# A state-space and feed-forward layer: a rebuilt prologue and layernorm sums, and the two dt products of a channel pair issued side by side

## The chip, the cores and the metric

The kernel runs on one core of one Trainium2 chip. The metric is the device time of one execution in microseconds, a median over runs. A core has five engines that run their own instruction streams and meet only at semaphores: TensorE (PE in the profile; PEld are its weight loads), VectorE (DVE), ScalarE (ACT), GpSimd (POOL) and SyncE (SP). Here SP loads weights and scan units, and POOL issues those transfers that add to what is already there, and most stores.

## The reference

A layer on x of 2 sequences x 1024 tokens x 1024 channels, all in 32-bit floats:

```python
xn = layernorm(x)
proj = xn @ W_in.T;  u, gate = proj[..., :2048], proj[..., 2048:]
u = silu(conv_b + causal convolution of u over 4 tokens)
ts, Bm, Cm = rms(split of u @ W_x.T into 64, 16, 16)
dt = softplus(ts @ W_dt.T + b_dt);  A = -exp(A_log)
for each token t:                      # state: 2048 channels x 16
    state = state * exp(dt_t * A) + (dt_t * u_t) * B_t
    y_t = sum over the 16 states of state * C_t
s = ((y + u * D) * silu(gate)) @ W_out.T
g = silu(gelu(xn @ inter_w + inter_b) @ output_w + output_b)
return x + s * g
```

## The kernel before

The 2048 tokens are cut into four chunks of 512 (`e`, `c`) for the dense parts and the layernorm, and into eight halves of 256 (`h`) for the scan. Channels lie on the 128 partitions: the 2048 scan channels are 16 tiles (`ch`), worked on in eight pairs (`i` or `j`, with `k` the tile of the pair). A scan *unit* is one channel tile of one half, so that a step `(h, i)` has two units, U0 and U1.

Each engine has its order written out by hand, as the loop over `h` and `i`. In a step TensorE goes through the weight tiles that `step_tiles` names, each eight products (16 records) into one of four accumulators `pm`, taken in turn: input tiles `x` of the next chunk, gate tiles `g`, feed-forward tiles `f`, and out products `out` of the half before, which go to `p_out` and need that half's units. An accumulator is free again once ScalarE has evicted it, at one of four points in its step (`evictions`). SP keeps four weight tiles loaded ahead, in TensorE's order, and its queue stops where a transfer has to wait.

VectorE does the scans: for each unit a first part (`scan_first`: four states' drive, two scans, a weighting) and the rest (`scan_rest`). ScalarE makes the decays that the scans need (`decays`, two buffers), four blocks to a unit. Between them lie the convolution of the next chunk (even halves), and the time steps of the next chunk (odd halves, the first half for its own): `dt_product` on TensorE (contraction over 64 rows, into `p_st[k]`), a chain of five activations on ScalarE (`dt_tile`), three operations on VectorE, a store by POOL into `spill`, from which SP loads a unit later. The first of a pair's two dt products follows the step's first weight tile, the second the fourth; in the engines' orders the first lies between the two units, the second at the end of the step.

The layernorm of a chunk sums over partitions by products with a matrix of 1/1024: `mean_sum` over the eight tiles of the chunk, `center` on VectorE, squares on ScalarE, `square_sum`, `ln_root`, and `normalise` on VectorE. For chunks 2 and 3 it lies in steps 6 and 7 of halves 1 and 3, with the mean right behind the load of the chunk into `xn`. The projection to 96 rows (`ssm_products`) accumulates over 16 products between an opening and a closing product with zeros.

Ahead of the loop, the prologue does chunk 0's layernorm, its 16 input tiles with convolutions, the projection, chunk 1's layernorm, four gate tiles and the dt of the first two pairs (`PRE_J = 2`). Its order on TensorE:

```python
pe.wait_ge(params_in, 16)
mean_sum(0, p_st[0][:, :])
square_sum(0, p_st[1][:, :], [dtb[:, 0], dtb[:, 1]])
mean_sum(1, p_st[0][:, :])
pe.wait_ge(xn_ready, 1)
ssm_open(0)
```

Of the kernel before, what the change touches and what calls it, by code (L numbers as in the profile page):

```python
# [9 lines left out]
P = 128  # L10
# [4 lines left out]
R = 64  # L15
# [55 lines left out]
def step_tiles(h, i):  # L71
# [22 lines left out]
    return f[:turns[0]] + out + f[turns[0]:] if turns else f + out  # L94
# [87 lines left out]

def gate_job(h, i):

    c = h // 2
    if h % 2 == 0 and i < 6:
        return c, i + 2
    if c < NCH - 1 and h % 2 == 1 and i >= 6:
        return c + 1, i - 6


def build(nc, xT, params, w_x, w_g, w_1, w_2, w_o, w_ssm, w_dt, outT):
# [7 lines left out]
    with ctx:  # L200
# [27 lines left out]
        ssm = sb("ssm", [SROWS, TC])  # L228
        gx = sb("gx", [P, 2, TC])
        wssm = sb("wssm", [P, 2, SROWS])  # L230
        wdt = sb("wdt", [R, 2, P])
# [9 lines left out]
        pre_wssm = hid[:, :, :].rearrange("p k t -> p (k t)")[:, 0:8 * SROWS].rearrange("p (n m) -> p n m", m=SROWS)  # L241
# [8 lines left out]
        x_in, mean_full, centered = sems("x_in", 2), sem("mean_full"), sem("centered")  # L250
        sq_full, sq_used, std_full = sem("sq_full"), sem("sq_used"), sem("std_full")
        rstd_full, xn_ready = sem("rstd_full"), sem("xn_ready")
        conv_tap, conv_done = sem("conv_tap"), sem("conv_done")
        u_full, gate_full, ut_stored = sem("u_full"), sem("gate_full"), sems("ut_stored", 2)
        wssm_full, wssm_used, wdt_full = sems("wssm_full", 2), sem("wssm_used"), sems("wdt_full", 2)
        ssm_full, ssm_evac, ssq_full, ms_full = sem("ssm_full"), sem("ssm_evac"), sem("ssq_full"), sem("ms_full")
# [75 lines left out]

        def combine_job(h, i):

            if h % 2 == 1 and h >= 3:
                return (h - 3) // 2, i
# [5 lines left out]
        def _(sp):  # L342
# [5 lines left out]
            def ssm_weights(e, j):  # L348
                for k in range(2):
                    sp.wait_ge(wssm_used, e * DT + 2 * j + k - 1)  # L350
                    sp.dma_start(wssm[:, k], w_ssm[2 * j + k]).then_inc(wssm_full[k], 16)

            def dt_weights(e, j):
                for k in range(2):
# [3 lines left out]
            def x_chunk(e):  # L358
                sp.dma_start(xn[e % 2][:, :, :], xT[:, :, toks(e)].rearrange("k p t -> p k t")).then_inc(x_in[e % 2], 16)
# [14 lines left out]
            sp.dma_start(par[:, :], params).then_inc(params_in, 16)  # L374
            x_chunk(0)
            x_chunk(1)
            sp.dma_start(pre_wssm, w_ssm[0:8].rearrange("n p m -> p n m")).then_inc(pre_wssm_full, 16)
            for ch in range(DT):
                weight(("x", ch), w_x[ch])
                if ch == 9:  # L380
                    sp.wait_ge(wssm_used, 8)
                    sp.dma_start(pre_wssm, w_ssm[8:16].rearrange("n p m -> p n m")).then_inc(pre_wssm_full, 16)
            for j in range(PRE_J):
                dt_weights(0, j)
                for k in range(2):
                    weight(("g", 2 * j + k), w_g[2 * j + k])
# [6 lines left out]
            for h in range(NH):  # L393
                c, half = h // 2, h % 2
                for i in range(NI):
# [5 lines left out]
                    for n, (kind, k) in enumerate(tiles):  # L401
                        if kind == "x":
                            src = w_x[2 * i + k]
                        elif kind == "g":
                            src = w_g[2 * gate_job(h, i)[1] + k]
                        elif kind == "f":
                            src = (w_1 if first_layer(k) else w_2)[k % CHUNK_F // 16 * GRP + k % 8]
                        else:
                            src = w_o[2 * i + k]
                        weight((h, i, kind, k), src)  # L410
# [20 lines left out]
        def _(pe):  # L431
            def product(out, key, rhs, start=True, stop=True):
                n = W_NO[key]
                pe.wait_ge(w_full[n % NW], 16 * (n // NW + 1))
                for k in range(8):
                    mm = pe.matmul(out, lhsT=wts[:, n % NW, k], rhs=rhs[:, k],  # L436
                                   start=start and k == 0, stop=stop and k == 7)
                mm.then_inc(product_done, 1)

            def bank_product(key, rhs):  # L440
                b = bank(key)
                wait(pe, evacuated[b], turn(key))
                product(pm[b][:, :], key, rhs)

            def mean_sum(e, out):
                pe.wait_ge(x_in[e % 2], 16 * (e // 2 + 1))
                if e == 1:
                    pe.wait_ge(centered, HT)
                for k in range(HT):
                    mm = pe.matmul(out, lhsT=col(C_ONES, 0, P), rhs=xn[e % 2][:, k],  # L450
                                   start=k == 0, stop=k == HT - 1)
                mm.then_inc(mean_full, 1)

            def square_sum(e, out, scratch, ks=range(HT)):
                if e >= 2:
                    pe.wait_ge(centered, HT * (e + 1))
                for k in ks:
                    pe.wait_ge(sq_full, HT * e + k + 1)
                    pe.matmul(out, lhsT=col(C_ONES, 0, P), rhs=scratch[k % 2],  # L459
                              start=k == 0, stop=k == HT - 1).then_inc(sq_used, 1)  # L460

            def ssm_open(e):
                if e == 0:
                    pe.wait_ge(zeros_set, 1)
                else:
                    pe.wait_ge(srs_full, e)
                if e >= 2:
# [727 lines left out]
```

## Time and profile before

| | us |
|---|---|
| median of 3 runs | 3365.92 |
| lowest and highest | 3362.59, 3370.19 |
| profiled execution, its own time | 3370.61 |
| its span, first to last instruction | 3368.8 |

The profile is of one execution, and the durations in the text come from it. Busy time is the time in which an engine has an instruction in work; matmuls overlap, so that the mean of one is longer than the distance between two. A product of 32-bit floats stands in the trace as two records. The chain that ended last is followed back from the last instruction to what released each step.

### The profile page before, as it was taken

The numbers are of one execution on the slowest core, as the hardware profiler recorded it, in microseconds if no ns is written. First come the engines' busy times: TensorE is split into PE (matmuls) and PEld (weight loads), VectorE is DVE, ScalarE is ACT, GpSimd is POOL, SyncE is SP. The second block draws the span as 40 slices with busy tenths as digits, with TensorE's granted clock in tenths as the row PEclk, the third lists the DMA queues.
The fourth block names the chain that finished last, engine by engine and source line by source line (L and its number), as shares of the span: only waits on it lengthen the run. The fifth ranks groups of instructions, "written<-read, shape, count | busy, mean of one in ns | idle before, by whom it ended". The sixth has DMA issues, their size and how long they took to land.

```text
span 3368.8 us, 28214 instructions
## 1 busy us (share of the span) xinstructions
PE 3301.9 (98%) x8600; PEld 1624.3 (48%) x8600; DVE 2987.2 (89%) x2464; ACT 1898.8 (56%) x3669; POOL 554.0 (16%) x707
## 2 busy tenths in 40 slices
PE   8999999999999999999999999999999999989999
PEld 3334444454444545545444554555444555545457
DVE  3259989999889999999888999999998999989994
ACT  2167666466667444567657544557767555445451
POOL 0001111112111111122211111112221211121220
PEclk9999999999999999999999999999999999999999
DMA  3247766889778777898878877789888888888987
GB/s 133 87 161 188 185 191 177 225 216 229 193 213 246 197 202 207 234 217 212 206 196 230 212 203 189 202 250 217 210 211 218 234 208 214 210 226 210 221 208 218
DMA packets 257814, 691.13 MB, mean 205 GB/s; under 512 B 34432, under 2 KB 89728, under 8 KB 253568
## 3 DMA queue, kind: packets, MB, share of 16 engines
q0 software_dynamic: 86896, 278.96, 42.2%
q1 hardware_dynamic: 145072, 336.97, 30.2%
q10 hardware_dynamic: 25696, 73.41, 6.0%
q8 instruction: 69, 1.13, 0.1%
q14 instruction: 81, 0.66, 0.1%
HBM read 389.35 MB, written 105.12 MB: 147 GB/s over the span
## 4 chain that ended last, share of the span: by engine, by line
PE 87%; DVE 5%; issue 3%; DMA 3%; ACT 1%; SPq 0%; DVEq 0%; ACTq 0%; POOL 0%; POOLq 0%
PE pm L436 71%; PE p_out L436 10%; PE p_st L496 2%; PE p_ssm L483 1%; DVE work L875 1%; DVE work L864 1%; DMA xn<-in_xT 1%; DMA work<-work 1%; DVE work L883 1%; PE p_ssm L450 1%; DMA wts<-in_w_o 0%; DMA wts<-in_w_g 0%; PE p_st L436 0%; PE p_st L459 0%; ACT decay L604 0%
## 5 line engine op out<-in xcount | busy, mean ns | idle before, releaser
L436 PE MATMUL pm<-xn,wts 128*128 128x512 f32 x4096 | 1790.9, 595 | 14.9 <-DMA wts<-in_w_g 7.9
L436 PEld LDWEIGHTS pm<-xn,wts 128*128 128x128 f32 x4096 | 778.0, 191 | 997.9 <-issue 995.7
L875 DVE TENSOR_TENSOR_SCAN work<-decay,work 128x1028 f32<-128x1028 f32 x512 | 1149.4, 2286 | 8.8
L604 ACT ACTIVATE decay<-unit,aneg 128x256 f32<-128x256 f32 x2048 | 864.3, 496 | 244.2 <-DVE work L875 233.2
L436 PE MATMUL pm<-hid,wts 128*128 128x512 f32 x2048 | 890.3, 593 | 1.0 <-ACT hid L678 1.0
L436 PEld LDWEIGHTS pm<-hid,wts 128*128 128x128 f32 x2048 | 387.7, 190 | 488.9 <-issue 486.5
L883 DVE TENSOR_TENSOR work<-work,cbc 128x2048 f32<-128x2048 f32 x256 | 585.7, 2288 | 28.7 <-DMA cbc<-bc_d 15.7
L864 DVE TENSOR_TENSOR work<-bbc,dtu 128x2048 f32<-128x2048 f32 x256 | 585.6, 2288 | 4.9 <-DMA work<-work 0.5
L1042 POOL DMA_DIRECT2D work<-work x255 | 224.8, 881 | 1697.9 <-DVE carry L885 1673.1
L436 PE MATMUL p_out<-yin,wts 128*128 128x256 f32 x1824 | 406.0, 381 | 15.4 <-issue 15.4
L436 PEld LDWEIGHTS p_out<-yin,wts 128*128 128x128 f32 x1824 | 347.3, 191 | 89.7 <-issue 45.1
L596 ACT ACTIVATE work<-carry 128x8 f32<-128x8 f32 x192 | 40.6, 212 | 413.3 <-issue 344.6
L1049 POOL DMA_DIRECT2D work<-work x127 | 116.1, 914 | 405.1 <-DMA work<-work 386.1
L604 ACT ACT_TABLE_LOAD x116 | 148.8, 1283 | 52.3 <-DVE work L875 50.8
L685 ACT ACTIVATE stage<-pm 128x512 f32<-128x512 f32 x128 | 73.6, 585 | 166.1 <-PE pm L436 162.8
L955 DVE SCALAR_TENSOR_TENSOR dtb<-dtb 128x512 f32<-128x512 f32 x64 | 43.9, 686 | 117.3 <-ACT dtb L731 117.3
L672 ACT ACTIVATE hid<-pm,par 128x512 f32<-128x512 f32 x128 | 85.1, 674 | 97.0 <-PE pm L436 94.8
L944 DVE SCALAR_TENSOR_TENSOR ut<-xin,par,ut 128x512 f32<-128x512 f32 x192 | 129.8, 745 | 0.0
L1065 POOL DMA_DIRECT2D g_d<-stage x96 | 91.4, 996 | 152.8 <-ACT stage L685 146.4
L941 DVE TENSOR_SCALAR ut<-xin,par 128x512 f32<-128x512 f32 x64 | 28.9, 482 | 92.9 <-ACT xin L627 91.7
L920 DVE TENSOR_TENSOR work<-work 128x512 f32<-128x512 f32 x128 | 85.8, 670 | 21.3 <-DMA work<-work 21.2
L633 ACT ACTIVATE ut<-ut,par 128x512 f32<-128x512 f32 x64 | 44.2, 722 | 100.8 <-DVE ut L944 100.8
(102 smaller groups left out, 1703.8 us busy)
## 6 DMA issues: line engine op xcount, KB each, us to landing
work<-work POOLq DMA_DIRECT2D x382, 514.0 KB, 6.2
wts<-in_w SPq DMA_DIRECT2D x256, 512.0 KB, 5.0
wts<-in_w_o SPq DMA_DIRECT2D x128, 512.0 KB, 4.4
unit<-spill SPq DMA_DIRECT2D x128, 384.0 KB, 5.2
wts<-in_w_x SPq DMA_DIRECT2D x64, 512.0 KB, 4.3
wts<-in_w_g SPq DMA_DIRECT2D x64, 512.0 KB, 4.5
g_d<-stage POOLq DMA_DIRECT2D x128, 256.0 KB, 7.1
spill<-ut ACTq DMA_DIRECT2D x76, 256.0 KB, 4.1
```

The source lines that it names most:

```text
L436: mm = pe.matmul(out, lhsT=wts[:, n % NW, k], rhs=rhs[:, k], start=start and k == 0, stop=stop and k == 7)
L604: ins = act.activation(decay[:, block_no % 2, n, 1:], unit[:, U % NU, 0], ACT.Exp, scale=aneg[:, a:a + 1])
L672: act.activation(hid[:, n % 8], pm[bank(key)][:, :], ACT.Identity, bias=col(C_B1, n)).then_inc(evacuated[bank(key)], 1)
L685: act.activation(stage[:, n % NG], pm[bank(key)][:, :], ACT.Copy).then_inc(evacuated[bank(key)], 1)
L864: dve.tensor_tensor(pair_view(U, j, 1, TS + 1), bbc[:, pair_states(j), :], dtu[:, :].unsqueeze(1).to_broadcast([P, 2 * Q, TS]), ALU.mult). ...
L875: dve.tensor_tensor_scan(flat, decay[:, n % 2].rearrange("p n t -> p (n t)"), flat, 0.0, ALU.mult, ALU.add).then_inc(decay_free, 1)
L883: dve.tensor_tensor(pair_view(U, j, 0, TS), pair_view(U, j, 1, TS + 1), cbc[:, pair_states(j), :], ALU.mult)\
L920: dve.tensor_tensor(work[:, a, 0:2, 0:TS], work[:, a, 0:2, 0:TS], work[:, a, 2:4, 0:TS], ALU.add).then_inc(folded, 1)
L944: ins = dve.scalar_tensor_tensor(out=ut[:, k], in0=xin[:, k, t:t + TC], scalar=w, in1=ut[:, k], op0=ALU.mult, op1=ALU.add)
L1042: pool.dma_start(work[:, to].rearrange("p n t -> p (n t)"), work[:, frm].rearrange("p n t -> p (n t)"), accum_op=ALU.add).then_inc(paired[ ...
L1049: pool.dma_start(work[:, held(U, 0)[0]].rearrange("p n t -> p (n t)"), work[:, held(U, 1)[0]].rearrange("p n t -> p (n t)"), accum_op=ALU. ...
L1065: pool.dma_start(g_d[f % 8, :, toks(f // CHUNK_F)], stage[:, n % NG], accum_op=ALU.add)\
```

## The change

Prologue. Chunk 0 is loaded as eight slices; VectorE sums them as they land (`sum_first`), and one product makes the mean. TensorE first does four products on zeros (`warm_up`). The eight squares have eight buffers. `normalise(0)` works tile by tile and the first input product waits for each tile. The projection weights are loaded once for all 16 tiles, after the first four input weights. Chunk 1's mean and variance are summed on VectorE and take one product each, between the input tiles. The last two state products, the square means and the first two dt products are put inside gate tiles (`between`). The dt of pair 1 and the evictions of gate tiles 2 and 3 move into step (0, 0).

Layernorm of chunks 2 and 3: POOL adds the chunk's eight tiles into two by four transfers in steps 1 to 4 (`add_x`), the mean takes two products, and `center` is one operation behind the second unit of step 6. The zero products are gone: the first and last of the 16 state products open and close the accumulation.

The dt products: the rows `ts` are copied to partitions 64 to 127 (`copy_ts`), the two weights of a pair lie on the two halves of the partitions, and both products follow the second weight tile of the step. On VectorE and POOL the second tile of a pair goes behind the first scans of the next step. In `step_tiles` the out products of step 0 of odd halves go behind all feed-forward tiles.

```diff
-        return f[:n] + out + f[n:] if turns else f + out
+        return f[:n] + out + f[n:] if turns and (half, i) != (1, 0) else f + out
...
-    return f[:turns[0]] + out + f[turns[0]:] if turns else f + out
+    return f[:turns[0]] + out + f[turns[0]:] if turns and i > 0 else f + out
...
+def late_dt_job(h, i):
+
+    return dt_job(*step_before(h, i)) if (h, i) != (0, 0) else None
...
             def dt_weights(e, j):
-                for k in range(2):
-                    wait(sp, dt_full, e * DT + 2 * j + k - 1)
-                    sp.dma_start(wdt[:, k], w_dt[2 * j + k]).then_inc(wdt_full[k], 16)
...
+                wait(sp, dt_full, e * DT + 2 * j)
+                sp.dma_start(wdt[:, :], w_dt[2 * j:2 * j + 2].rearrange("k r m -> (k r) m")).then_inc(wdt_full, 16)
...
+            for k in range(HT):
+                sp.dma_start(xn[0][:, k], xT[k, :, toks(0)]).then_inc(x0_in[k], 16)
+                if k == 3:
+                    sp.dma_start(par[:, :], params).then_inc(params_in, 16)
+            for ch in range(NW):
                 weight(("x", ch), w_x[ch])
...
+            sp.dma_start(pre_wssm, w_ssm.rearrange("n p m -> p n m")).then_inc(pre_wssm_full, 16)
+            sp.dma_start(xn[1][:, :, :], xT[:, :, toks(1)].rearrange("k p t -> p k t")).then_inc(x_in[1], 16)
+            for ch in range(NW, DT):
+                weight(("x", ch), w_x[ch])
+            dt_weights(0, 0)
+            for ch in range(2 * PRE_J):
+                weight(("g", ch), w_g[ch])
+            dt_weights(0, 1)
+            for kind, k in step_tiles(0, 0)[0:2]:
+                weight((0, 0, kind, k), tile_source(0, 0, kind, k))
             sp.wait_ge(bc_stored, 32)
...
+            def mean_sum(e):
+                if e < 2:
+                    pe.wait_ge(x_summed, e + 1)
+                    pe.matmul(p_st[0][:, :], lhsT=col(C_ONES, 0, P), rhs=x_sum[e], start=True, stop=True).then_inc(mean_full, 1)
+                else:
+                    pe.wait_ge(sum_in, 16 * 4 * (e - 1))
+                    pe.wait_ge(srs_full, e)
+                    for k in range(2):
+                        mm = pe.matmul(p_ssm[:, :], lhsT=col(C_ONES, 0, P), rhs=xin[:, k, 0:TC], start=k == 0, stop=k == 1)
+                    mm.then_inc(mean_full, 1)
...
             def dt_product(e, j, k):
                 n = e * DT + 2 * j + k
...
+                pe.wait_ge(wdt_full, 16 * (e * NI + j + 1))
+                if k == 0:
+                    pe.wait_ge(ssm_ready, e + 1)
+                else:
+                    pe.wait_ge(ts_copied, 16 * (e + 1))
                 wait(pe, dt_bank_free, n - 1)
...
+                rows = slice(k * R, (k + 1) * R)
+                pe.matmul(p_st[k][:, :], lhsT=wdt[rows, :], rhs=ssm[rows, :], start=True, stop=True).then_inc(dt_full, 1)
+
+            def dt_products(e, j):
+
+                wait(pe, dt_bank_free, e * DT + 2 * j)
+                for k in range(2):
+                    dt_product(e, j, k)
...
+            warm_up()
             pe.wait_ge(params_in, 16)
...
+            mean_sum(0)
+            square_sum(0)
             for j in range(NI):
                 for k in range(2):
                     bank_product(("x", 2 * j + k), xn[0])
                 if j > 0:
                     ssm_products(0, j - 1)
...
+                if j == 2:
+                    mean_sum(1)
+                if j == 4:
+                    square_sum(1)
             bank_product(("g", 0), xn[0])
...
+            bank_product(("g", 1), xn[0], {4: lambda: ssm_products(0, NI - 1), 6: lambda: ssm_square_means(0)})
+            bank_product(("g", 2), xn[0], {5: lambda: dt_product(0, 0, 0)})
+            bank_product(("g", 3), xn[0], {3: lambda: dt_product(0, 0, 1)})
+            dt_products(0, 1)
...
-                        if n == 0 and dt_job(h, i):
-                            dt_product(*dt_job(h, i), 0)
+                        if n == (4 if (h, i) == (0, 0) else 1) and dt_job(h, i):
+                            dt_products(*dt_job(h, i))
...
-                        if n == 3 and dt_job(h, i):
-                            dt_product(*dt_job(h, i), 1)
...
                     evict(h, i, 0)
+                    if (h, i) == (0, 0):
+                        dt_tile(0, 1, 0)
...
+                    if (h, i) == (0, 0):
+                        for k in range(2):
+                            gate_tile(0, 1, k, ("g", 2 + k))
+                        gate_store(0, 1, [("g", 2), ("g", 3)])
+                        dt_tile(0, 1, 1)
                     evict(h, i, 1)
...
                     scan_first(U0)
+                    if (h, i) == (0, 0):
+                        dt_tile(0, 1, 0)
+                    if late_dt_job(h, i):
+                        dt_tile(*late_dt_job(h, i), 1)
                     scan_rest(U0)
...
-                    if half == 1 and c + 2 < NCH and i == NI - 2:
-                        center(c + 2, p_ssm[:, :])
                     scan_rest(U1)
-                    if dt_job(h, i):
-                        dt_tile(*dt_job(h, i), 1)
...
+                    if half == 1 and c + 2 < NCH and i == NI - 2:
+                        center(c + 2)
...
+            def copy_ts(e):
+
+                pool.wait_ge(bc_stored, 32 * (e + 1))
+                pool.dma_start(ssm[R:2 * R, :], ssm[0:R, :]).then_inc(ts_copied, 16)
...
+                if n == 0:
+                    pool.dma_start(xin[:, :, 0:TC], src).then_inc(sum_in, 16)
+                else:
+                    pool.dma_start(xin[:, :, 0:TC], src, accum_op=ALU.add).then_inc(sum_in, 16)
```

## Rows read from the trace of the kernel before

**Rows 1.** The page, busy time: us, share of the span, instructions.
```profile
PE 3301.9 (98%) x8600; PEld 1624.3 (48%) x8600; DVE 2987.2 (89%) x2464; ACT 1898.8 (56%) x3669; POOL 554.0 (16%) x707
```

**Rows 2.** Busy time by stretch: length, five engines, granted clock, DMA share, GB/s.
```profile
37.80:222.80 185.00, 171.31 (x383) 72.34 (x382) 59.10 (x81) 51.85 (x102) 2.33 (x4) 0.96 0.30 107
222.80:636.00 413.20, 413.19 (x948) 178.09 (x949) 388.53 (x341) 277.55 (x508) 54.31 (x70) 1.00 0.70 186
...
1415.70:1821.10 405.40, 390.87 (x1015) 191.00 (x1015) 362.77 (x294) 269.19 (x482) 88.71 (x115) 0.99 0.85 211
...
2940.80:3310.10 369.30, 352.84 (x945) 180.50 (x945) 338.55 (x255) 185.11 (x378) 78.88 (x96) 0.98 0.91 221
```

**Rows 3.** The chain that ended last, first 70 us: start us, us, what.
```profile
1.19 8.22 DMA xn<-in_xT
...
19.09 0.70 DVE xn L966
...
19.81 0.64 ACT dtb L751
...
28.15 0.70 ACT dtb L755
...
28.86 3.37 DVE dtb L971
...
37.83 27.47 PE pm L436 x64
```

**Rows 4.** The same chain, 110 to 300 us.
```profile
118.22 16.65 PE pm L436 x32
...
178.94 6.87 PE pm L436 x16
...
193.53 1.93 PE p_st L496 x4
...
254.40 27.66 PE pm L436 x64
282.07 1.05 PE p_st L496 x2
```

**Rows 5.** DMA issues of the first 40 us: size of one, median us to landing.
```profile
par<-in_params SPq DMA_DIRECT2D x1, 317.0 KB, 3.3
```

**Rows 6.** TensorE's waits: us in total, times, longest.
```profile
PE p_ssm L450 <- DMA xn<-in_xT: 9.3, 2, 6.6
...
PE pm L436 <- DMA wts<-in_w_g: 7.9, 3, 4.1
PE p_ssm L469 <- ACT xin L755: 7.6, 1, 7.6
PE pm L436 <- DMA wts<-in_w_x: 4.8, 1, 4.8
PE p_st L459 <- ACT dtb L751: 2.8, 2, 1.4
```

**Rows 7.** Instructions in order of time, half 3, 1474 to 1481 us.
```profile
1474.95 1.12 PE L496 MATMUL p_st<-ssm,wdt 64*128 64x512 f32 x2
...
1476.20 0.67 ACT L724 ACTIVATE dtb<-p_st,par 128x512 f32<-128x512 f32 x1
...
1480.08 0.63 ACT L731 ACTIVATE dtb<-dtb 128x512 f32<-128x512 f32 x1
```

**Rows 8.** The chain that ended last, at a later layernorm and in half 7.
```profile
1742.74 9.90 PE p_ssm L450 x16
...
2961.61 15.14 issue
2976.75 9.03 PE p_out L436 x32
```

**Rows 9.** Waits for the dt chain, of all engines.
```profile
DVE dtb L955 <- ACT dtb L731: 117.3, 23, 13.8
...
ACT dtb L724 <- PE p_st L496: 6.1, 6, 3.9
```

More of the change, by code:

```diff
@@ L431, in _, with product @@
         def _(pe):
-            def product(out, key, rhs, start=True, stop=True):
+            def product(out, key, rhs, start=True, stop=True, between={}):
                 n = W_NO[key]
@@ L435, in product @@
                 for k in range(8):
+                    if k in between:
+                        between[k]()
+                    if key == ("x", 0):
+                        if k < 7:
+                            pe.wait_ge(first_ready, k + 1)
+                        else:
+                            pe.wait_ge(xn_ready, 1)
                     mm = pe.matmul(out, lhsT=wts[:, n % NW, k], rhs=rhs[:, k],
-                                   start=start and k == 0, stop=stop and k == 7)
+                                   start=start and k == 0, stop=stop and k == 7, skip_group_check=bool(between))
@@ L438, in product, with bank_product @@
                 mm.then_inc(product_done, 1)
-            def bank_product(key, rhs):
+            def bank_product(key, rhs, between={}):
                 b = bank(key)
                 wait(pe, evacuated[b], turn(key))
-                product(pm[b][:, :], key, rhs)
-            def mean_sum(e, out):
-                pe.wait_ge(x_in[e % 2], 16 * (e // 2 + 1))
-                if e == 1:
[L448 to L452, printed above, removed]
@@ L454, in square_sum, with warm_up @@
-            def square_sum(e, out, scratch, ks=range(HT)):
-                if e >= 2:
-                    pe.wait_ge(centered, HT * (e + 1))
+                product(pm[b][:, :], key, rhs, between=between)
+            def warm_up():
+                pe.wait_ge(zeros_set, 1)
+                for _ in range(4):
+                    pe.matmul(p_ssm[:, :], lhsT=zeros[:, 0:1].to_broadcast([P, P]), rhs=zeros[:, 0:1].to_broadcast([P, TC]),
+                              start=True, stop=True)
+            def mean_sum(e):
[8 more added lines that the diff above has]
+                    mm.then_inc(mean_full, 1)
@@ L457, in square_sum @@
+            def square_sum(e, ks=range(HT)):
+                if e == 1:
+                    pe.wait_ge(sq_added, 3)
+                    pe.matmul(p_st[1][:, :], lhsT=col(C_ONES, 0, P), rhs=hid[:, 4], start=True, stop=True).then_inc(sq_used, 1)
+                    return
                 for k in ks:
-                    pe.wait_ge(sq_full, HT * e + k + 1)
-                    pe.matmul(out, lhsT=col(C_ONES, 0, P), rhs=scratch[k % 2],
+                    pe.wait_ge(sq_full, squares_before(e) + k + 1)
+                    pe.matmul(p_ssm[:, :] if e else p_st[1][:, :], lhsT=col(C_ONES, 0, P), rhs=ln_sq[k % 2] if e else first_sq[k],
@@ L524, in _ @@
                 more = c < NCH - 1
-                if more and half == 0:
-                    ssm_open(c + 1)
                 for i in range(NI):
@@ L972, in normalise @@
                 dve.wait_ge(rstd_full, e + 1)
+                if e == 0:
+                    for k in range(HT):
+                        dve.tensor_tensor(xn[0][:, k], xn[0][:, k], std, ALU.mult).then_inc(first_ready if k < HT - 1 else xn_ready, 1)
+                    return
+                x = xn[e % 2][:, :, :]
+                dve.wait_ge(centered, HT + e)
                 dve.tensor_tensor(x, x, std.unsqueeze(1).to_broadcast([P, HT, TC]), ALU.mult).then_inc(xn_ready, 1)
@@ L1114, in _ @@
                     add_pair(U0, 0)
+                    if (h, i) == (0, 0):
+                        store_dt(0, 1, 0)
+                    if late_dt_job(h, i):
+                        store_dt(*late_dt_job(h, i), 1)
+                    if half == 1 and c + 2 < NCH and 1 <= i <= 4:
+                        add_x(c + 2, i - 1)
                     if combine_job(h, i):
```

253 lines of the change are left out of this document (135 added, 118 removed).

## The prediction

> **What bounds the kernel now.** I read the page's busy times first, then the same by stretch, then the chain that ended last, then each engine's waits. The page shows TensorE busy 98% of the 3368.8 us span and VectorE 89% [rows 1]: TensorE sets the end, and VectorE is close behind it, so that a gain on TensorE counts only while VectorE can follow. By stretch [rows 2]: TensorE idles and runs at a mean granted clock of 0.96 from 37.8 to 222.8; in the first half (222.8 to 636) it is busy without a hole, beside 388.5 us of VectorE; in halves 3 and 7 it has holes of 14.5 and 16.5 us. A matmul of 512 columns is two records, 27.47 us for 64 of them at the start of the chain [rows 3], that is 0.429 us a record and 6.87 us a weight tile. The sum below is a walk along TensorE's chain, in which I take out or put in what the diff changes.
>
> **1. Up to the first input product (37.83 us before).** Now the first chunk lands as one transfer (1.19 + 8.22 = 9.4 us), TensorE forms the mean from 16 records, ending at 19.1, then comes the first subtraction (0.70), a square (0.64), 16 records of squares, the root (0.70), the reciprocal (3.37) and one multiply of all eight tiles [rows 3]. After: eight slices, of which VectorE adds seven as they land. Bytes and queue are the same, so the last slice lands at 9.4, and one add of about 0.7 ends at 10.2. One two-record product gives the mean (0.86 and some 0.2 to drain): 11.3. Subtract and square: 12.75. Sixteen records: 6.87 and 0.2, 19.8. Root 20.5, reciprocal 23.9, first multiply of one tile 24.6, where the first product starts. That is 13.2 us earlier. But TensorE then has nothing from 19.8 to 24.6. After its wait of 4.8 us before 118.22, 32 records took 16.65 instead of 32 x 0.429 = 13.73 us [rows 4], so I charge 2.9 us: a gain of 10.3. The four warm-up products lie where TensorE has no data, and cost nothing; the old means, without them, ended 9.7 us after the data, where 16 records are 6.87: if they don't help, 2 to 3 us are lost again.
>
> The transfers speak against one step. By the Trainium skill (DMA: Bandwidth & Descriptors, "Anatomy of one DMA") a transfer costs about 2.0 us and its bytes over 436 GB/s, and the page asks for 1 MiB or more each. One behind the other, eight slices of 256 KB would by that take an estimated 21 us, and the forecast would rise by about 12 us. The row: the 317 KB of parameters landed in 3.3 us after their issue, with the chunk queued right behind, and parameters and chunk together were in at 9.4 [rows 3, 5]. So queued transfers share the fixed part, and I keep 9.4; what is left over is rival C.
>
> **2. Input products to the first gate tile (141.1 us before, from 37.83 [rows 3] to 178.94 [rows 4]).** Sixteen tiles are 109.9 us, eight pairs of state products 1.72 each, 13.8. The rest goes: the wait of 4.8 us for input weights with 2.9 of slow records after it (the second load of projection weights held SP's queue; all of them are now loaded at the start), the squares of the second chunk (16 records and the waits between them), the closing product 0.86 [rows 6]. Added: two single products, 0.86 each. VectorE's and ScalarE's sums for them lie in pauses beside the input products, where VectorE is busy 59 of 185 us [rows 2]. The last state pair moves into the next part: 123.6 us, a gain of 17.5.
>
> **3. Four gate tiles (178.94 to 222.8 before).** 27.5 us of tiles, 1.72 for the moved state pair, 0.86 for the square means, and the time-step ("dt") products. Before, SP's wait for those held up gate weights: 7.9 us of waits [rows 6] and, by the price of part 1, about 3 of slow records; these go, since the weights are queued ahead of the second dt weights. A dt product costs 1.05, and the 64 records behind it 27.66 instead of 27.47 [rows 4]: 1.24 with both changes of shape, twice that is 2.48. Two separate ones and one pair (below: 1.67) give 34.2 us, a gain of 9.7. The sum so far is 37.5: the main loop starts at about 185 on TensorE.
>
> **4. The price in the first step.** The third tile of the main loop needs the accumulator of the third gate tile, and its eviction now lies in the loop, behind unit 0's arrival (about 195, behind the broadcasts), two sets of decays, a dt chain of 4.5 us on ScalarE [rows 7], and VectorE's first scans. I get 209 for the eviction and 199 for TensorE's request: 10.2 us of new waiting, 2.9 of slow records. Against it the old slow start of the loop (1.7) and a dt product that is now in a pair (0.8): net 26.9 us are left. Bounds: 16 if unit 0 comes 10 us later, 37 without the wait.
>
> **5. The 29 other dt pairs.** Before, the two lie two or three tiles apart: 2.48 us a pair. No row shows products on two halves of the partitions. Two adjacent ones on the same half took 1.93, with the exit 2.12 [rows 4]: that is the bound without overlap, 0.36 saved. Full overlap takes 1.24, 1.24 saved. Each product is two records in order, and the second record of the first can't start before its first: so I expect the first record of the second product beside the second of the first, three of four record times, 1.67 us, 0.81 saved; 29 times is 23.5 us (10.4 to 36).
>
> By the Trainium skill (TensorEngine Tiling (Array Packing), "Key Properties") different row tiles execute their weight loads and products in parallel, up to 2x. No row here shows that; followed to the letter it is rival B.
>
> **6. Sums and holes of the later layernorms (halves 1 and 3).** Two means of 16 records become 4: 12 x 0.429 x 2 = 10.3 us. The opening and closing zero products of three chunks: five of 0.86 outside what is counted, 4.3. The old holes: TensorE waited 9.3 for the new chunk and 7.6 for the root [rows 6], and after the longer wait ran 16 records in 9.90 instead of 6.87 [rows 8]: with an estimated 4 for the two other places, 24 in all. POOL's additions in DRAM-to-SBUF transfers now feed the mean, a step or more ahead, so that this wait goes. But the centring goes behind the second unit of step 6 on VectorE. VectorE needs 362.8 / 8 = 45.3 us a step in half 3 [rows 2], then 4.4 for centring, and ScalarE 1.3 for two squares: 51 us after its start of the step, while TensorE asks after 37 us of step and one tile, 44. I charge 10 each, with slow records: 20 (bounds 0 and 32). Net of the part: 18.6 us.
>
> **7. The out products of the first step in half 7.** They move behind all six feed-forward tiles. Before, they waited 15.14 us for VectorE's last unit, and 32 records then took 9.03 instead of 6.91 [rows 8]. Three tiles are 20.6 us, more than the wait: it goes, 17.2 us.
>
> **8. What is hidden.** VectorE's second dt tile waits for ScalarE 117.3 us in all [rows 9]; it moves behind the next unit's first scans, which cover it. Queued behind it are that unit's scans, and POOL's store, which moves likewise, past one addition; the unit that reads it is loaded a step later. The change of SP's waits (one transfer for two weights) lies behind four prefetched tiles. This is no term of TensorE's chain, but gives VectorE the slack to follow.
>
> **The sum.** 26.9 + 23.5 + 18.6 + 17.2 = 86 us. From the profiled execution's 3370.6 (span and 1.8 us around it) that gives 3285. The runs shown have a median 4.7 lower, inside the roundness of several terms: I say 3285.
>
> **Rivals.** *A, no overlap:* the two dt products run one after the other; 13 us dearer, 3298. For it: no trace row of overlap, and 1.93 us for two. *B, full overlap:* 12.5 cheaper, 3272. *C, the start is given back:* slices land late, or ScalarE, with two more dt chains and a gate pair in step 0, is late to free accumulators for longer; VectorE, too, has hardly a hole in the first half. Without part 4's net: 3312. *D, slower:* ScalarE reads the first dt product right behind it in half 3 (1474.95 and 1476.20 [rows 7]); the pair ends one tile later, 6.87 + 1.67 - 1.24 = 7.3 us. Behind that read stand the decays of the second unit, VectorE's scans, and the evictions that free TensorE's accumulators. If each of 30 pairs passes this on, 219 us are lost; from 86 of them (39%) on the kernel is no faster; with 60% it is 3416. Against it: four accumulators let TensorE run four tiles ahead (27 us), before ScalarE waited for a dt product only six times, 6.1 us [rows 9], and a wait in one step is caught up in the next.
>
> **How the numbers follow.** Forecast 0.46, A 0.17, B 0.13, C 0.16, D 0.08 (of which half is near no change or slower). A measurement of this kernel tells 0.2%, 6.7 us, from no change. Faster 0.94, same 0.02, slower 0.04. The forecast's own range is some 15 us to either side (parts 4 and 6); to hold 8 in 10, with A and B and most of C, I take 3260 to 3322.
>
> **What would show it.** First input product near 25 us; the gate tiles near 151; main loop near 185, with one hole of about 10 us before its third tile. A dt pair with exit near 1.67 us. A hole of 4 to 14 us before the first square sum in step 7 of halves 1 and 3, none before the root; none at the first out product of half 7. VectorE's wait for ScalarE's dt chain far below 117 us. I am wrong if TensorE shows new waits for evictions in most steps (D), or if the first hole is 30 us.

## The result, and the profile after

The changed kernel takes 3335.95 us (median of 4 runs, 3334.5 to 3339.44), beside 3366.85 for the kernel before (4 runs): a ratio of 0.9908, with a 95% interval of 0.9893 to 0.9924. It is faster by 31 us, not by the 82 of the forecast, and 14 us above the upper end of the range. The profiled execution took 3334.5, its span 3332.7.

The page's busy times, which answer to [rows 1]:

```profile
PE 3235.5 (97%) x8526; PEld 1605.8 (48%) x8526; DVE 2999.0 (90%) x2463; ACT 1895.0 (57%) x3665; POOL 560.4 (17%) x719
```

TensorE's work shrank by 66.4 us (3301.9 to 3235.5), but the span by only 36.1: it now idles for some 97 us instead of 67. So about half of the work saved came back as waiting. Busy time by stretch, as in [rows 2]; the stretches are the first half, halves 3, 5 and 7:

```profile
189.30:610.80 421.50, 406.25 (x950) 176.70 (x949) 390.06 (x343) 283.73 (x516) 54.45 (x71) 0.98 0.72 194
...
1383.50:1780.40 396.90, 376.44 (x999) 187.57 (x998) 351.13 (x277) 256.91 (x464) 90.31 (x117) 0.97 0.86 214
...
2175.70:2558.30 382.60, 382.60 (x1028) 191.01 (x1028) 362.34 (x290) 263.99 (x474) 86.44 (x114) 1.00 0.89 224
...
2901.30:3274.00 372.70, 352.77 (x945) 179.78 (x943) 339.05 (x255) 182.84 (x377) 78.45 (x96) 0.97 0.89 218
```

The first half is 8.3 us longer than before, with 15 us of holes where there were none; half 7 is 3.4 longer. Half 5, whose only edits on TensorE are seven dt pairs and a closing zero product less, is full in both traces, and 382.6 long instead of 392.1 (before):

```profile
2207.90:2600.00 392.10, 392.10 (x1030) 192.79 (x1029) 362.44 (x290) 265.20 (x474) 86.50 (x113) 1.00 0.87 217
```

The start of each half on TensorE (its first tile), in both traces, and by how much the changed kernel is ahead (us):

| half | 0 | 1 | 2 | 3 | 4 | 5 | 6 | 7 | end of 7 |
|---|---|---|---|---|---|---|---|---|---|
| before | 222.8 | 636.0 | 1028.7 | 1415.7 | 1821.1 | 2207.9 | 2600.0 | 2940.8 | 3310.1 |
| after | 189.3 | 610.8 | 990.9 | 1383.5 | 1780.4 | 2175.7 | 2558.3 | 2901.3 | 3274.0 |
| lead | 33.5 | 25.2 | 37.8 | 32.2 | 40.7 | 32.2 | 41.7 | 39.5 | 36.1 |

The lead is won in the prologue and grows in halves 1, 3 and 5, which have seven dt pairs each. It shrinks in the even halves (six pairs in half 0, one each in the others), and in half 7. TensorE's waits tell where, to be read beside [rows 6] (us in total, times, longest):

```profile
PE pm L458 <- ACT hid L701: 28.7, 3, 19.8
PE p_ssm L491 <- ACT xin L774: 18.8, 3, 12.2
PE pm L458 <- ACT gx L684: 15.2, 1, 15.2
PE pm L458 <- issue: 11.4, 5, 5.1
PE pm L458 <- DVE xn L1044: 7.2, 1, 7.2
PE p_st L476 <- DVE hid L1004: 5.1, 1, 5.1
PE pm L458 <- DVE xn L1040: 5.0, 1, 5.0
```

The old waits for the chunk and for weights are gone. In their place stand the gelu of the hidden tiles (L701; 19.8 of it in step (7, 0), 8.2 in (3, 0)), the squares of chunks 2 and 3 (L774, 12.2 in step (3, 7)), the eviction of gate tile 2 (L684, the hole of the first step), and the normalised chunk 3 (L1044). The long holes also take the clock: the mean granted clock was 0.53 from 1733 to 1747 and 0.50 from 2925 to 2945, about TensorE's lower level of 1.2 GHz, each time around or just after the engine had stood idle for 12 to 20 us.

**The pair.** One dt pair, TensorE's instructions in order of time, to be held against the single product of [rows 7]:

```profile
319.95 1.02 PE L458 MATMUL pm<-xn,wts 128*128 128x512 f32 x2
320.90 1.13 PE L523 MATMUL p_st<-ssm,wdt 64*128 64x512 f32 x4
321.96 1.55 PE L458 MATMUL pm<-xn,wts 128*128 128x512 f32 x3
```

Four records, two products, take 1.13 us; before, two records took 1.12. In the trace the records start at 320.90, 320.91, 321.44 and 321.44. The whole group of them, before in the first fence and after in the second (busy, mean ns of one record):

```profile
L496 PE MATMUL p_st<-ssm,wdt 64*128 64x512 f32 x128 | 71.3, 639 | 0.0
```
```profile
L523 PE MATMUL p_st<-ssm,wdt 64*128 64x512 f32 x128 | 37.2, 641 | 0.0
```

By the Trainium skill (TensorEngine Tiling (Array Packing), "Key Properties") products on different row tiles run in parallel; the trace agrees, with 0.01 us between the two starts.

**The prologue.** The timeline of its first 36 us on VectorE and TensorE, to be held against [rows 3] (the last bracket is the idle time before, and its releaser):

```profile
9.36 3.08 DVE L1004 TENSOR_TENSOR hid<-hid,xn 128x512 f32<-128x512 f32 x4 [1.88 <-DMA xn<-in_xT]
...
12.59 2.04 PE L476 MATMUL p_st<-hid,par 128*128 128x512 f32 x2 [5.13 <-DVE hid L1004]
16.07 6.64 PE L491 MATMUL p_st<-hid,par 128*128 128x512 f32 x10 [1.44 <-ACT hid L784]
...
26.05 3.35 DVE L1036 RECIPROCAL dtb<-dtb 128x512 f32<-128x512 f32 x1 [6.30 <-ACT dtb L778]
...
30.28 6.23 PE L458 MATMUL pm<-xn,wts 128*128 128x512 f32 x10 [4.98 <-DVE xn L1040]
```

The sum ends at 12.4 us instead of the forecast 10.2, and the mean product takes 2.04 us, its two records at half clock. The first input product starts at 30.28, not at 24.6.

The waits of the dt chain, as in [rows 9]:

```profile
ACT dtb L747 <- PE p_st L523: 92.7, 20, 7.3
DVE dtb L990 <- ACT dtb L754: 30.3, 8, 10.5
```

VectorE's wait of 117.3 has become 30.3, as forecast; ScalarE's, 6.1 before, has become 92.7.

### The profile page after: what moved, and what is told of

Same layout as the page of the kernel before. It is cut to its first block, busy times and chain, and to the rows that moved or that the text cites. A ratio compares the mean times of both kernels' runs of the same rounds, so it can differ in the third digit from the quotient of the medians.

```text
span 3332.7 us, 28026 instructions
## 1 busy us (share of the span) xinstructions
PE 3235.5 (97%) x8526; PEld 1605.8 (48%) x8526; DVE 2999.0 (90%) x2463; ACT 1895.0 (57%) x3665; POOL 560.4 (17%) x719
## 3 DMA queue, kind: packets, MB, share of 16 engines
q8 instruction: 69, 1.13, 0.1%
## 4 chain that ended last, share of the span: by engine, by line
PE 42%; DVE 6%; issue 5%; DMA 2%; ACT 2%; DVEq 0%; POOL 0%; ACTq 0%; POOLq 0%
PE pm L458 34%; PE p_out L458 6%; DVE work L910 2%; DVE work L899 2%; DMA work<-work 2%; DVE work L918 1%; ACT decay L627 1%; PE p_st L458 0%; DMA wts<-in_w_o 0%; PE p_ssm L506 0%; PE p_st L523 0%; DVE work L955 0%; DVE yin L961 0%; DVE yin L959 0%; PE p_ssm L458 0%
## 5 line engine op out<-in xcount | busy, mean ns | idle before, releaser
L458 PE MATMUL pm<-xn,wts 128*128 128x512 f32 x4096 | 1787.3, 595 | 36.9 <-ACT gx L684 15.2
L458 PE MATMUL pm<-hid,wts 128*128 128x512 f32 x2048 | 894.0, 595 | 30.7 <-ACT hid L701 28.7
L747 ACT ACTIVATE dtb<-p_st,par 128x512 f32<-128x512 f32 x64 | 43.6, 681 | 123.9 <-PE p_st L523 92.7
L616 ACT ACTIVATE work<-zeros 128x8 f32<-128x8 f32 x64 | 13.6, 213 | 156.3 <-issue 132.9
```

Source lines behind the costliest of these rows:

```text
L458: mm = pe.matmul(out, lhsT=wts[:, n % NW, k], rhs=rhs[:, k], start=start and k == 0, stop=stop and k == 7, skip_group_check=bool(between))
```

## The experiments

All were timed in rounds against the kernel before, whose median was 3367.9 beside the first four, 3366.47 beside the next four, 3365.18 beside the last two.

**1. The out products back at the turn.** The changed kernel, with the two lines of `step_tiles` as before.

```diff
-        return f[:n] + out + f[n:] if turns and (half, i) != (1, 0) else f + out
+        return f[:n] + out + f[n:] if turns else f + out
...
-    return f[:turns[0]] + out + f[turns[0]:] if turns and i > 0 else f + out
+    return f[:turns[0]] + out + f[turns[0]:] if turns else f + out
```

> The changed kernel (3336 us, with a hole of 19.8 us on TensorE before the second-layer tile f216 of half 7 and one of 8.2 before f88 in half 3) with the out products of step 0 of the odd halves put back between the first-layer and the second-layer tiles. Theory S (ScalarE and VectorE set the pace there; TensorE only chooses for what it waits): f216 starts within 4 us of where it did, and the out products are worked off inside the hole: 4 to 12 us faster, 3324 to 3332. Theory T (the step of the forecast: moving them saves the old wait of 15 us and more): the old wait comes back on top, some 15 us slower, 3351.

Measured: 3319.7 us, ratio 0.9857 (0.9844 to 0.9871), 16 us faster than the changed kernel, more than expected. The wait for the gelu shrinks to almost nothing, and the wait before the out products that comes back (line two) is smaller:

```profile
PE pm L458 <- ACT hid L701: 0.6, 2, 0.4
PE p_out L458 <- issue: 11.6, 1, 11.6
```

28.7 - 0.6 - 11.6 = 16.5, about the whole gain. Why the gelu is late is seen in the changed kernel's own timeline of ScalarE in step (7, 0):

```profile
2922.81 0.22 ACT L619 ACTIVATE work<-carry 128x8 f32<-128x8 f32 x1 [10.78 <-issue]
...
2923.26 3.30 ACT L627 ACTIVATE decay<-unit,aneg 128x256 f32<-128x256 f32 x8 [0.24 <-issue]
2926.47 0.66 ACT L695 ACTIVATE hid<-pm,par 128x512 f32<-128x512 f32 x1
2930.49 1.70 ACT L627 ACTIVATE decay<-unit,aneg 128x256 f32<-128x256 f32 x4 [3.35 <-DVE work L910]
2935.64 0.22 ACT L619 ACTIVATE work<-carry 128x8 f32<-128x8 f32 x1 [3.45 <-issue]
2935.76 1.69 ACT L627 ACTIVATE decay<-unit,aneg 128x256 f32<-128x256 f32 x4
2937.35 1.24 ACT L695 ACTIVATE hid<-pm,par 128x512 f32<-128x512 f32 x2
...
2939.90 1.91 ACT L701 ACTIVATE hid<-hid 128x2048 f32<-128x2048 f32 x1
```

The hidden tiles' evictions and their gelu stand in ScalarE's order behind carries and decays of the new half, and ScalarE idles 10.78, 3.35 and 3.45 us on the way. Only the middle one ends with a scan of VectorE. The other two end as an adding transfer of POOL lands: one issued at 2909.51 for the last unit of half 6 landed at 2922.74, 13.2 us later, one issued at 2926.16 landed at 2935.57, 9.4 us later. The median of their kind is 6.3, and 13.2 is the longest of the trace. On VectorE the stretch holds a wait of 7.10 us for the broadcast of C, issued at 2909.62 and landed 13.9 us later:

```profile
2923.49 2.29 DVE L918 TENSOR_TENSOR work<-work,cbc 128x2048 f32<-128x2048 f32 x1 [7.10 <-DMA cbc<-bc_d]
```

The out products need the end of that last unit on VectorE, which waits for a second adding transfer (issued at 2923.26, landed at 2932.99). So the out products and the gelu wait for the same late transfers, the gelu 6 to 7 us longer. At the turn, the 9 us of out products run while the gelu is being finished; behind the second-layer tiles they cover nothing. In the kernel before, the gelu ended at 2983.04, inside the out products' 2976.75 to 2985.78 [rows 8]:

```profile
2981.13 1.91 ACT L678 ACTIVATE hid<-hid 128x2048 f32<-128x2048 f32 x1
```

**2. The pair behind the first tile.** The changed kernel with `dt_products` one tile earlier (n == 0), where the first dt product was.

```diff
-                        if n == (4 if (h, i) == (0, 0) else 1) and dt_job(h, i):
+                        if n == (4 if (h, i) == (0, 0) else 0) and dt_job(h, i):
```

> The changed kernel with the dt pair behind the first weight tile of the step instead of the second. Theory D (ScalarE waits 92.7 us for dt products behind the second tile, is late for its evictions by that, and TensorE's holes in the loop come from there): ScalarE's wait falls under 30 us and the time by 8 us or more, to 3328 or lower. Theory S (ScalarE catches up inside a step, the holes come from VectorE's work and the order around them): the wait falls likewise, the time stays within 4 us of 3336.

Measured: 3351.7 us, ratio 0.9951 (0.9939 to 0.9964), 16 us *slower* than the changed kernel. ScalarE's wait for the product did fall, from 92.7 to 13.4 us, and nothing was gained by it; TensorE now waits itself:

```profile
ACT dtb L747 <- PE p_st L523: 13.4, 7, 7.2
...
PE p_st L523 <- ACT dtb L748: 22.0, 3, 13.9
PE p_st L523 <- issue: 8.0, 2, 4.1
```

The first line of the two on TensorE is a bank `p_st` that ScalarE has not read yet (13.9 us in step (3, 7)); the second is the copy of the `ts` rows, which in step (1, 1) came 4 us late for the second product. Neither theory fits: the edit took ScalarE's wait away and brought 30 us of new waits on TensorE, so that it doesn't show what the first is worth alone. The place behind the second tile is the better one.

**3. The two products apart.** The changed kernel, the products on their own partition halves but at tiles 0 and 3.

```diff
-                        if n == (4 if (h, i) == (0, 0) else 1) and dt_job(h, i):
-                            dt_products(*dt_job(h, i))
+                        if n == (4 if (h, i) == (0, 0) else 0) and dt_job(h, i):
+                            dt_product(*dt_job(h, i), 0)
+                        if n == (5 if (h, i) == (0, 0) else 3) and dt_job(h, i):
+                            dt_product(*dt_job(h, i), 1)
```

> The changed kernel with the two dt products of a pair apart again, behind the first and the fourth tile, each still on its own half of the partitions. A pair then costs about 2.48 us with its changes of shape, against about 1.24 as the profile after shows it: 36 us more TensorE work over 29 pairs. Theory T (TensorE's work counts in full): 3372. Theory S: a third to two thirds of it is hidden in holes that TensorE has anyway, 3348 to 3360.

Measured: 3360.67 us, ratio 0.9981 (0.9971 to 0.999), 25 us slower than the changed kernel. The group of products is back at its old length (busy 70.7 us, 37.2 in the changed kernel):

```profile
L523 PE MATMUL p_st<-ssm,wdt 64*128 64x512 f32 x128 | 70.7, 641 | 0.0
```

So the neighbourhood of the two saves 33.5 us of TensorE's work, of which 25 reach the end. ScalarE's wait is small here too (13.4 us), since the first product is back behind the first tile: the 25 us are those of neighbourhood and place together. No other gain of the change has a run of its own.

**4. The moved out products alone.** The kernel before, with only the two lines of experiment 1 as the change has them.

```diff
-        return f[:n] + out + f[n:] if turns else f + out
+        return f[:n] + out + f[n:] if turns and (half, i) != (1, 0) else f + out
...
-    return f[:turns[0]] + out + f[turns[0]:] if turns else f + out
+    return f[:turns[0]] + out + f[turns[0]:] if turns and i > 0 else f + out
```

> The kernel before with one part of the change alone: out products of step 0 of the odd halves behind all feed-forward tiles. The forecast's step: 17 us faster than before, 3350. Theory S: TensorE waits for the activation of the hidden tiles at the same place instead, and the out products come on top: within 6 us of before, 3361 to 3373.

Measured: 3382.37 us, ratio 1.004 (1.0027 to 1.0052): 14.5 us slower than the kernel before, and worse than either theory. The wait of 15.14 us [rows 8] is gone, and a longer one is there:

```profile
PE pm L436 <- ACT hid L678: 27.9, 3, 18.8
```

The next four are made from experiment 1, 3319.7 us.

**5. The centring ahead of the second unit's remaining scans.**

```diff
+                    if half == 1 and c + 2 < NCH and i == NI - 2:
+                        center(c + 2)
                     scan_rest(U1)
...
-                    if half == 1 and c + 2 < NCH and i == NI - 2:
-                        center(c + 2)
```

> The kernel with the out products at the turn (3320 us), and the centring of chunks 2 and 3 back in its old place on VectorE, before the rest of the second unit of step 6. Theory C (the new place of the centring makes TensorE's holes of 5.7 and 12.2 us before the first square sum of step 7): both holes shrink to a few us and the time falls by 8 to 16, to 3304 to 3312. Theory V (VectorE's work of steps 6 and 7 sets the pace, wherever the centring lies in it): the holes shrink, TensorE waits for the normalised chunk or for evictions a step later instead, and the time stays within 5 us of 3320.

Measured: 3303.87 us, ratio 0.9812 (0.9798 to 0.9827), 16 us faster than experiment 1. In half 3 the centring starts at 1704.90 us instead of 1725.27, and TensorE's waits for the squares go from 18.5 (longest 12.2) to

```profile
PE p_ssm L491 <- ACT xin L774: 10.2, 6, 3.2
...
PE pm L458 <- DVE xn L1044: 8.1, 1, 8.1
```

in six short pieces; the wait for the normalised chunk stays. The waits themselves shrink by less than the time; the rest is clock: with the same 8526 records TensorE is busy for 3228.5 us instead of 3235.7. Between the first step and half 7, experiment 1 ran at the half level from 944, 1033, 1722 and 1787 us on, 34 us in all; this one only from 1743 and 1774 on, 10 us.

**6. The gate evictions ahead of the loop.** ScalarE evicts gate tiles 2 and 3 and stores them before the first step.

```diff
+            for k in range(2):
+                gate_tile(0, 1, k, ("g", 2 + k))
+            gate_store(0, 1, [("g", 2), ("g", 3)])
...
-                        for k in range(2):
-                            gate_tile(0, 1, k, ("g", 2 + k))
-                        gate_store(0, 1, [("g", 2), ("g", 3)])
```

> The kernel with the out products at the turn (3320 us), and ScalarE's eviction and store of gate tiles 2 and 3 back ahead of the loop, into the 11 us in which it waits for unit 0. Theory G (their place behind the decays makes the hole of 15 us before TensorE's third tile of the loop): that hole goes, a smaller one of 5 to 10 us stays two tiles later, at the eviction of the loop's first gate tile; 6 to 12 us faster, 3308 to 3314. Theory S0 (in the first half VectorE sets the pace, from unit 0's arrival on): TensorE waits elsewhere for as long, within 3 us of 3320.

Measured: 3312.81 us, ratio 0.9841 (0.9826 to 0.9856), 7 us faster than experiment 1. The hole of 15.0 us is now

```profile
PE pm L458 <- issue: 13.9, 7, 4.7
...
PE pm L458 <- DMA wts<-in_w_x: 1.9, 1, 1.9
```

1.9 us before the third tile, and 4.7 before the first feed-forward tile of the step (the longest of the first line).

**7. Eight warm-up products** in place of four (`range(8)`).

> The kernel with the out products at the turn (3320 us), and eight products on zeros at the start instead of four, so that TensorE is busy until just before the first mean. Theory W (the granted clock falls to half between the warm-up and the mean, and the mean and half of the squares run slow for that): mean and squares take 8 us instead of about 11, first input product 3 us earlier, 3317. Otherwise, if unit 0's arrival decides when the first half begins, whatever TensorE does before: 3320.

Measured: 3321.2 us, ratio 0.9866 (0.9851 to 0.9881): no change. The stretches of the warm-up, the pause, and the mean and squares:

```profile
2.00:10.40 8.40, 8.35 (x16) 3.28 (x14) 2.76 (x4) 0.44 (x2) 0.00 (x0) 1.00 0.93 293
10.40:13.00 2.60, 0.06 (x1) 0.09 (x1) 2.08 (x4) 0.00 (x0) 0.00 (x0) 0.88 1.04 419
13.00:22.60 9.60, 8.16 (x10) 2.94 (x11) 5.08 (x9) 6.10 (x9) 0.00 (x0) 0.50 1.04 363
```

The 1.00 of the first row is no measurement up to 5.5 us, where the trace's first record of the clock lies: until 5.4 us the records came 0.85 us apart, then 0.43, so that the first products ran at the lower level. After them and a pause of only 2.6 us the mean and the squares still ran at a granted clock of 0.50. The four products more did not carry the clock over, and so the run doesn't tell what a full clock would be worth there.

**8. Unit 0 between the broadcasts.** Its load goes ahead of the second halves of B and C.

```diff
-            scan_unit(0)
+                if j == 0:
+                    scan_unit(0)
```

> The kernel with the out products at the turn (3320 us), and unit 0's load issued on SP before the second half of the broadcasts of B and C instead of behind all four. Theory S0 (unit 0's arrival at 202.7 us, behind 4 MB of broadcasts, decides when VectorE's and ScalarE's part of the loop begins, and with that the hole of 15 us and the first half): unit 0 arrives 4 to 8 us earlier, and the time falls by as much, 3312 to 3316. Otherwise the second broadcasts are late for the first unit's second part and take it back: 3320.

Measured: 3318.55 us, ratio 0.9857 (0.984 to 0.9873), within 1.2 us of experiment 1. Unit 0 landed at 198.5 us instead of 204.2 in experiment 1, and the hole shrank to

```profile
PE pm L459 <- ACT gx L685: 10.2, 1, 10.2
```

but the second halves of the broadcasts landed later, at 203.2 and 205.7 (200.1 and 203.2 in experiment 1). What the first step won did not reach the end: on VectorE, half 0 starts 5.7 us earlier than in experiment 1, half 4 2.1 us, half 7 no longer earlier at all. Why the lead melts was not followed further.

**9 and 10. Together.** Experiments 1, 5 and 6 in one kernel; and with experiment 8 on top.

> The changed kernel with three edits at once: the out products of the first step back at the turn between the two layers of feed-forward tiles, the centring of the later chunks ahead of the second unit's remaining scans, and the evictions of gate tiles 2 and 3 ahead of the loop. Theory S (the three holes lie in different places and each was on the path, so the gains add): against the before of these runs the first edit alone gave 47 us, the centring 16 more, the gates 7 more, so 3294 to 3300, a ratio near 0.979, with no wait above 3 us for the squares and at most 5 us at the entry of the main loop. Rival T (the gains overlap, since TensorE waits later for VectorE or ScalarE anyway): 3302 to 3306, the hole of the half that follows growing by the gain.

> The three edits with unit 0's load between the two halves of the broadcasts as a fourth. With the gate evictions out of its way, VectorE's first scan waits for this load. Theory S (VectorE's lag is what the first half still pays for): 3 to 5 us faster than the three edits alone, 3290 to 3296. Rival T (the second halves of the broadcasts are needed as soon, so that the lag only moves): within 2 us of the three edits.

Measured: 3295.01 us (3293.63 to 3302.34), ratio 0.9793 (0.9779 to 0.9806), and 3295.56 us, ratio 0.9789 (0.9776 to 0.9802). The three gains add; the fourth edit adds nothing, as its rival theory expected. The three-edit kernel is 70 us faster than the one before and some 40 faster than the change. What its TensorE still waits for:

```profile
PE p_out L458 <- issue: 15.4, 2, 15.1
PE pm L458 <- issue: 13.6, 7, 4.7
PE p_ssm L491 <- ACT xin L774: 10.1, 6, 3.1
PE pm L458 <- DVE xn L1044: 9.6, 1, 9.6
```

The first is the wait of [rows 8] again, at its old size: VectorE's end of half 6's last unit, behind the two adding transfers (here 13.3 and 8.0 us from issue to landing).

## Why the prediction was wrong

**Part 7, the out products of half 7: the wrong sign, and the largest error.** The step that failed: "Three tiles are 20.6 us, more than the wait: it goes, 17.2 us." Those three tiles are second-layer tiles, and they can't start before the gelu of the first layer. Between the two layers the old order had the out products, whose 9.03 us covered the gelu's remaining time. Of ScalarE's queue, where the gelu stands behind carries and decays that wait for the same late transfers, the step said nothing. Measured: 14.5 us lost when it is done alone (experiment 4), 16 won when it is undone (experiment 1). Against the forecast of +17.2 that is some 32 us of the 51 by which the time was missed. The edit also cost 8.2 us in half 3, which the part did not name.

**Part 6, the later layernorms: right about the centring, wrong about the old holes.** The new wait before the first square sum came where the part put it: 5.7 us in half 1 and 12.2 in half 3 (4 to 14 forecast). The centring alone, put back, gave 16 us (experiment 5), close to the 20 that the part charged for its place. The term that failed is the gain, "24 in all" for the old holes. The wait of 7.6 for the root went with the zero product, but 7.2 us of waiting for the normalised chunk, the next link of the same chain, stand in its place before the third tile of half 4; and 5.1 us are new in step (2, 0), where TensorE goes on as ScalarE, behind a dt chain, has evicted a gate tile. From the start of half 1 to that of half 5 the lead grew by only 7.0 us. The 16 pairs in these halves are worth 16 x 1.15 = 18.4 (part 5 below), and the out products' hole in half 3 took 8.2 and some clock: about nothing is left for part 6, where the forecast had 18.6.

**Parts 1 to 3, the prologue: nearly right in the sum.** The main loop starts at 189.3 instead of 185. Parts 2 and 3 were met: the first gate tile comes 125.4 us after the first input product (123.6, and 1.7 of it slow records), and the four gate tiles take 33.7 (34.2). Part 1 missed by 5.7 us, in two steps. "Bytes and queue are the same, so the last slice lands at 9.4": it landed at 11.33, and the sum was 2.2 us late. Then the mean and the first squares ran at half clock (granted clock 0.50 from 12 to 20 us): the squares ended at 25.3 instead of 19.8, another 3.3. This the part had named as its condition: "if they don't help, 2 to 3 us are lost again". From there to the first product it took 5.0 us, as forecast (4.8). The slow records that part 1 charged for the wait before the first product came, too: granted clock 0.57 from 30 to 34 us. By the Trainium skill (DMA: Bandwidth & Descriptors, "Anatomy of one DMA"), whose figures stand there for transfers that GpSimd issues, the slices, read as one transfer behind the other, would have landed at an estimated 21 us. SyncE issued these; the trace is far nearer to the forecast, and the rule, so read, does not hold here.

**Part 4, the first step: the mechanism held, the hole is larger.** 15.2 us instead of 10.2, the third tile waiting for the eviction that part 4 names. The term that was off is "unit 0's arrival (about 195 ...)": it came at 202.7, and ScalarE idled from 191.4 until then:

```profile
202.76 1.28 ACT L627 ACT_TABLE_LOAD   x1 [11.31 <-issue]
```

Its load could only be issued at 194.06, as POOL's store of the unit's time steps, issued at 185.84, had landed (193.97); then it took 8.6 us. Both lay beside four broadcasts issued from 185.2 to 187.3. Experiment 6 shows what the place of the evictions cost: 7 us. Rival C came in part: of the 25.2 us of lead at the start of half 1, some 6 are those of five pairs (5 x 1.15), so that 19 are left of the 26.9 that parts 1 to 4 forecast.

**Part 5, the pairs: the right mechanism, undersized.** "I expect the first record of the second product beside the second of the first, three of four record times, 1.67 us" failed, in the good direction. Both pairs of records run side by side, and a pair costs 1.15 us between its neighbours, what one product cost before. That is rival B, and 29 pairs x 1.15 = 33 us of TensorE's work instead of 23.5. Half 5 bears it out: it is 9.5 us shorter, with seven pairs, 7 x 1.15 = 8.1, and a zero product of 0.86 less. Rival A is refuted.

**Part 8 held, and rival D is refuted.** VectorE's wait fell from 117.3 to 30.3, and ScalarE's new wait of 92.7 us (3 us a pair, where D had 7.3) is hidden at least in half 5: TensorE has no hole there, with seven pairs. Nor does it wait for evictions in most steps; the one hole that fits D is that of step (2, 0).

The terms in one line, as far as the runs size them: of the 51 us by which the forecast was too low, 32 are part 7, some 19 part 6, 4 the start of the main loop and 5 the first step's hole; the pairs give some 10 back. The parts are measured on different kernels, so that this is an account, not a sum that must close.

## What to carry to other kernels

Before work is moved out of the way of a wait, ask what the work that takes its place needs, and on which queue that is made: two consumers of one late result can be reordered without gain, and the first one may have been covering the second's delay. An operation of 4.4 us that was put 20 us later on a nearly full engine (the centring) cost 16 us; the three orders put back here (out products, centring, gate evictions) were worth some 40 us together and added up, with holes in different places. And a saving of work on the engine that sets the end should be checked half by half: it arrived in full where TensorE had no hole (half 5) and partly elsewhere.

## What the runs showed of the hardware

- Two products over 64 rows each, on the two halves of the partitions and with their own outputs, started 0.01 us apart, both records of each, and took 1.13 us together. Between neighbours of full shape the pair cost as much as one product.
- Eight slices of 256 KB with the parameters between them moved more slowly than one transfer of 2 MB behind the parameters, with other loads queued behind in both. The slices were issued from 0.74 to 4.49 us; the last landed at 11.33, the one transfer at 9.4. The first 10 us of DMA, before in the first fence, after in the second:

```profile
DMA packets 1468, 3.00 MB, mean 300 GB/s; under 512 B 32, under 2 KB 32, under 8 KB 1468
```
```profile
DMA packets 1209, 2.30 MB, mean 230 GB/s; under 512 B 125, under 2 KB 125, under 8 KB 1209
```

  Why is open: no run changed the slices alone.
- In a pause of 2.6 us behind 9.4 us of products on zeros TensorE's granted clock fell to 0.50 and stayed there for the next 10 us (experiment 7). Whether the pause or the zeros did it, no run tells.
- At the start of half 7, an adding transfer issued within 0.4 us of two broadcasts of B and C took 13.2 us to land (median 6.3), the broadcast of C 13.9 (median 10.5). That they slowed each other is not shown; no run moved them there.
